# Storing the output of a small vision tower in two halves from two DMA queues

## The chip, the cores and the metric

The kernel runs on one core of one Trainium2 chip. The metric is the device time of one execution in microseconds (us), lower is better; it is given as the median of several runs. Beside it there is one profiled execution, whose span runs from the first to the last instruction.

## The reference

An input of 8 images (3 x 128 x 128) goes through a tower of two blocks of width 64. Every block adds to the 512 tokens (8 images x 64 patches) what a mixer makes of their layer norm, and then what a feed-forward part makes of the new layer norm. The first mixer is attention, the first feed-forward part a mixture of 64 experts with two per token; the second mixer is a filter over 40 earlier tokens, the second feed-forward part has two routed layers. The last lines are what the change touches:

```python
def _L1_ffn_ref(x, route_id, Wi, bi, Wr, br, Ws, bs, Wo, bo):
    ...
    h = jax.nn.relu(flat @ Wi.T + bi)
    for l in range(n_layers):
        ...
        h = jax.nn.relu(shared + routed + h)
    out = h @ Wo.T + bo
    return out.reshape(*x.shape[:-1], out.shape[-1])
...
h = h + _L1_attn_ref(_layernorm(h, axis=-1), ...)
h = h + _L1_ffn_ref(_layernorm(h, axis=-1), ...)
return h
```

The output has 8 x 64 x 64 values in float32, 128 KB.

## The kernel before

The program is written out by hand for each engine: one block with a function each for SP (`sync`), GpSimd, ScalarE (`scalar`), VectorE (`vector`) and TensorE (`tensor`). Each engine runs its function in order; semaphores that are counted up by one engine and waited for by another set the order between them. A DMA is issued in the order of the engine that issues it and counts its semaphore up by 16 when it has landed.

The 512 tokens lie as 4 chunks (`J` = 4) of 128 partitions (`P`), 64 values (`D`) each. So `h4`, the tile of the output, is 128 partitions x 4 x 64, and the output in memory has the same shape, 128 x 4 x 64: a partition's row is 1,024 B in one piece, and two chunks of it are 512 B.

SP issues all large loads at the start, then the rows of the gates for the mixture of experts (L385, up to 88 us), and then waits until `h4_ready` has been counted to 4. It stores `h4` with one DMA (L389) and waits for its landing; that is the end of its function.

At the end of the second block the four chunks go their way one after the other. TensorE makes the second routed layer of a chunk (L1066, `by_group`), VectorE adds a bias (L752), TensorE turns the chunk round (L1046, `turn_back`), ScalarE applies the relu (L563; the last chunk is done by VectorE, L762), TensorE projects it (L1075, `project_out`), and VectorE adds the kept sum to it (L756, `add_out`) and counts `h4_ready`. VectorE's own order is: additions of the chunks 0 and 1, relu of the chunk 3, additions of the chunks 2 and 3. TensorE's is: projections 0 and 1, turning of the chunk 3, projections 2 and 3. ScalarE's last instruction is the relu of the chunk 2; its function then ends. At the end of the block (L84) every engine drains and all meet.

ScalarE's queue issues three small loads in the kernel (L468, L469, L500), and no store. The names in the profile leave digits off: `h` stands for `h4` here.

Of the kernel before, what the change touches and what calls it, by code (L numbers as in the profile page):

```python
# [26 lines left out]
J = N // P  # L27
# [55 lines left out]
def build_tower(nc, I, out):  # L83
    with ExitStack() as ctx:  # L84
        def sb(name, shape, dt=F32):
            return ctx.enter_context(nc.sbuf_tensor(name, shape, dt))

        def sem(name):
            return ctx.enter_context(nc.semaphore(name))
# [8 lines left out]

        pos_table = sb("pos_table", [3, N + D])
        early = sb("early", [P, sum(c for _, c in EARLY.values())])  # L100
        late = sb("late", [P, sum(c for _, c in LATE.values())])

        def part(tile, table, name, height=None):
# [35 lines left out]
        wp = sb("wp", [P, KB, D])  # L139
        zeros = sb("zeros", [P, N], BF16)  # L140
        pos_hid = sb("pos_hid", [D + 2, N])
        pos_w2 = wide[0:D + 2, 7 * N:7 * N + D]
# [8 lines left out]
        h4 = sb("h4", [P, J, D])  # L151
# [32 lines left out]
        w2e = sb("w2e", [HID, E, D])  # L184
# [41 lines left out]
        w_gexp_old = gexp[:, :, :, :].rearrange("p h l b -> p (h l b)").rearrange("p (g l o) -> p g l o", l=NL, o=HID)  # L226


        dma = {n: sem("dma_" + n) for n in ("pos", "pos_w2", "early", "late", "wp", "qkvg", "wo", "w2e", "wi", "experts", "gates_out", "out")}
        dma_x = [sem(f"dma_x{k}") for k in range(KB // 2)]  # L230
        dma_gates = [sem(f"dma_gates{u}") for u in range(RING)]
        routed = sem("routed")
# [81 lines left out]
        h4_ready = sem("h4_ready")  # L314
# [42 lines left out]
        @block.sync  # L357
        def _(sp):

            sp.dma_start(wp[:, :, :], I["wp"]).then_inc(dma["wp"], 16)  # L360
            for k in range(KB // 2):
                sp.dma_start(patches[:, 2 * k:2 * k + 2, :], I["patches"][:, 2 * k:2 * k + 2, :]).then_inc(dma_x[k], 16)
            sp.dma_start(early[:, :], I["early"]).then_inc(dma["early"], 16)
            sp.dma_start(w_qkvg[:, :, :, :], I["qkvg"]).then_inc(dma["qkvg"], 16)
            sp.dma_start(late[:, :], I["late"]).then_inc(dma["late"], 16)

            sp.dma_start(w_experts[:, :, :, :], I["wr_t"].rearrange("h (l e) o -> h l e o", l=NL)).then_inc(dma["experts"], 16)
            for k in range(4):
                for r in range(2):
                    at = r * E // 2 + 8 * k  # L370
                    sp.dma_start(w1_two[r * D:(r + 1) * D, 8 * k:8 * k + 8, :], I["w1"][:, at:at + 8, :]).then_inc(dma_w1[k], 16)
                if k == 0:
                    for j in range(J):
                        sp.dma_start(wo_rows[j * HC:(j + 1) * HC, :, :], I["wo_diag"][j * HC:(j + 1) * HC, :, j * D:(j + 1) * D]).then_inc(dma["wo"], 16)
            sp.dma_start(w2e[:, :, :], I["w2e"]).then_inc(dma["w2e"], 16)

            sp.wait_ge(c_kept, 1)
            sp.dma_start(gates_dram.ap(), c_t[:, :]).then_inc(dma["gates_out"], 16)
            sp.wait_ge(dma["gates_out"], 16)
            for i in range(E // 2):  # L380
                u = i % RING
                if i >= RING:
                    sp.wait_ge(prod_ready, i - RING + 1)
                for r in range(2):
                    sp.dma_start(gates_sb[r * D:(r + 1) * D, u, :],  # L385
                                 gates_dram.ap()[r * E // 2 + i:r * E // 2 + i + 1, :].to_broadcast([D, N])).then_inc(dma_gates[u], 16)

            sp.wait_ge(h4_ready, J)
            sp.dma_start(out, h4[:, :, :]).then_inc(dma["out"], 16)  # L389
            sp.wait_ge(dma["out"], 16)  # L390

        @block.gpsimd
        def _(pool):
# [62 lines left out]
        def _(act):  # L456
# [104 lines left out]
            for c in range(J - 1):  # L561
                act.wait_ge(ffn_made, J * NL + c + 1)
                A(ffn_out[:, c * P:(c + 1) * P].rearrange("p (y x b) -> p y b x", b=B, x=NP),  # L563
                  bank[HID_BANKS[c]][:, 0:P].rearrange("p (y b x) -> p y b x", b=B, x=NP), ACT.Relu,
                  bias=bs[:, NL - 1:NL]).then_inc(ffn_relu, 1)

        @block.vector
        def _(dve):
# [614 lines left out]
```

## Time and profile before

| | us |
|---|---|
| median of three runs | 125.96 |
| lowest and highest of them | 125.88, 126.65 |
| the profiled execution | 126.19 |
| its span | 124.4 (124.393) |

The profiled execution's own time is 1.80 us longer than its span. In the rows below a start or a window is given in us from the beginning of the span. PE is TensorE's matmuls, PEld its weight loads, DVE is VectorE, ACT ScalarE, POOL GpSimd, SPq and ACTq the queues in which SP and ScalarE issue DMAs.

### The profile page before, as it was taken

The numbers are of one execution on the slowest core, as the hardware profiler recorded it, in microseconds if no ns is written. First come the engines' busy times: TensorE is split into PE (matmuls) and PEld (weight loads), VectorE is DVE, ScalarE is ACT, GpSimd is POOL, SyncE is SP. The second block draws the span as 40 slices with busy tenths as digits, with TensorE's granted clock in tenths as the row PEclk, the third lists the DMA queues.
The fourth block names the chain that finished last, engine by engine and source line by source line (L and its number), as shares of the span: only waits on it lengthen the run. The fifth ranks groups of instructions, "written<-read, shape, count | busy, mean of one in ns | idle before, by whom it ended". The sixth has DMA issues, their size and how long they took to land.

```text
span 124.4 us, 2961 instructions
## 1 busy us (share of the span) xinstructions
PE 115.5 (93%) x980; PEld 58.5 (47%) x985; DVE 80.2 (64%) x192; ACT 61.8 (50%) x129; POOL 50.7 (41%) x100
## 2 busy tenths in 40 slices
PE   5998899898999999999999999999998989969992
PEld 2344799894452333333232332333233753848871
DVE  0007345546558459999987998698689788462242
ACT  4201723931696857477257527735666177241240
POOL 7807629996558656667866611101110000000000
PEclk9999999999999999999999999999999999999999
DMA  4999999999400126666756777535600000000001
GB/s 104 340 425 447 427 286 221 254 277 373 173 8 0 40 76 206 200 217 202 196 171 196 201 208 204 190 113 173 172 0 0 0 0 0 0 5 5 0 5 42
DMA packets 8546, 19.14 MB, mean 154 GB/s; under 512 B 2512, under 2 KB 2960, under 8 KB 8147
## 3 DMA queue, kind: packets, MB, share of 16 engines
q1 hardware_dynamic: 8368, 18.90, 48.1%
q8 instruction: 8, 0.13, 0.5%
q10 hardware_dynamic: 163, 0.06, 0.2%
q14 instruction: 7, 0.06, 0.2%
HBM read 18.69 MB, written 0.26 MB: 152 GB/s over the span
## 4 chain that ended last, share of the span: by engine, by line
PE 75%; DVE 13%; DMA 5%; issue 2%; SPq 1%; ACT 1%; DVEq 0%
PE banks L933 25%; PE banks L947 22%; PE banks L1066 6%; PE banks L841 6%; DMA wide<-in_patches 5%; DVE wide L735 3%; PE banks L987 2%; PE banks L886 2%; PE banks L903 2%; DVE stats L593 1%; DVE centred L598 1%; DVE mean_var L596 1%; DVE wide L698 1%; DVE wide L605 1%; PE banks L1046 1%
## 5 line engine op out<-in xcount | busy, mean ns | idle before, releaser
L519 ACT ACTIVATE hb<-banks,late 128x512 f32<-128x512 f32 x60 | 36.9, 687 | 22.6 <-PE banks L933 21.9
L933 PE MATMUL banks<-x_two,w_two 64*128 64x512 f32 x128 | 32.1, 616 | 0.3
L947 PE MATMUL banks<-hb,w2e 128*64 128x512 f32 x128 | 30.4, 603 | 0.0
L698 DVE SCALAR_TENSOR_TENSOR wide<-banks,b_t,room 128x512 f32<-128x512 f32 x31 | 23.1, 746 | 4.4 <-PE banks L947 4.4
L704 DVE TENSOR_TENSOR half<-half,wide 128x512 f32<-128x512 f32 x29 | 20.4, 703 | 1.0
L933 PEld LDWEIGHTS banks<-x_two,w_two 64*128 64x128 f32 x128 | 10.9, 185 | 19.5 <-issue 11.9
L947 PEld LDWEIGHTS banks<-hb,w2e 128*64 128x64 f32 x128 | 7.9, 136 | 20.8 <-ACT hb L519 10.8
L453 POOL COPY w_two<-w_experts 128x256 f32 x16 | 6.9, 436 | 22.4 <-PE banks L933 19.7
L453 POOL COPY w_own<-w_experts 128x256 f32 x27 | 12.0, 450 | 7.4 <-issue 6.5
L436 POOL TENSOR_TENSOR w_experts<-w_experts,ws_t 128x256 f32<-128x256 f32 x16 | 11.0, 730 | 2.4 <-DMA w_experts<-in_wr_t 2.4
L775 PE MATMUL banks<-zeros 128*128 128x512 bf16 x28 | 8.9, 435 | 1.6 <-POOL zeros L408 1.3
L841 PE MATMUL banks<-mn_t,w_qkvg 128*64 128x128 f32 x128 | 7.4, 274 | 0.2 <-DVE mn_t L618 0.2
L841 PEld LDWEIGHTS banks<-mn_t,w_qkvg 128*64 128x64 f32 x128 | 7.0, 137 | 0.8 <-issue 0.8
L466 ACT ACT_TABLE_LOAD x5 | 6.4, 1283 | 1.7 <-PEq L1171 1.7
L462 ACT ACTIVATE std<-mean_var,eps 128x4 f32<-128x4 f32 x4 | 1.2, 298 | 11.2 <-DVE mean_var L596 11.2
L752 DVE TENSOR_TENSOR room<-banks,room 128x128 f32<-128x128 f32 x8 | 2.3, 292 | 6.6 <-PE banks L1066 6.6
L593 DVE BATCH_NORM_STATS2 stats<-banks 128x6 f32<-128x64 f32 x16 | 2.8, 222 | 5.4 <-PE banks L987 2.6
L611 DVE TENSOR_SCALAR half_bg<-early 128x8 f32<-128x8 f32 x1 | 0.2, 171 | 9.0 <-DMA early<-in_early 9.0
L775 PEld LDWEIGHTS banks<-zeros 128*128 128x128 bf16 x33 | 3.3, 109 | 4.1 <-POOL zeros L408 1.3
L623 DVE COPY room<-banks 128x512 f32<-128x512 f32 x3 | 2.1, 692 | 3.9 <-PE banks L841 3.9
L689 DVE TENSOR_SCALAR hb<-banks,late 128x512 f32<-128x512 f32 x4 | 3.0, 751 | 2.3 <-PE banks L933 2.1
L453 POOL COPY w_qkvg<-w_experts 128x256 f32 x8 | 3.7, 460 | 2.0 <-issue 1.6
(177 smaller groups left out, 152.5 us busy)
## 6 DMA issues: line engine op xcount, KB each, us to landing
room<-gates_dram SPq DMA_DIRECT2D x64, 128.0 KB, 3.1
w_experts<-in_wr_t SPq DMA_DIRECT2D x1, 2048.0 KB, 14.3
w_two<-in_w SPq DMA_DIRECT2D x8, 256.0 KB, 10.2
w2e<-in_w2e SPq DMA_DIRECT2D x1, 2048.0 KB, 15.1
wide<-in_patches SPq DMA_DIRECT2D x3, 512.0 KB, 5.5
w_qkvg<-in_qkvg SPq DMA_DIRECT2D x1, 1024.0 KB, 8.4
late<-in_late SPq DMA_DIRECT2D x1, 620.5 KB, 9.3
wo_rows<-in_wo_diag SPq DMA_DIRECT2D x4, 64.0 KB, 14.0
```

The costliest lines, as they stand in the source:

```text
L436: nc.gpsimd.tensor_tensor(w_experts[:, :, e, :], w_experts[:, :, e, :], ws_t[:, :, :], ALU.add).then_inc(summed, 1)
L453: nc.gpsimd.tensor_copy(routed_weights(g), w_experts[:, :, bass.ds(e, 1), :].rearrange("h l e o -> h l (e o)")).then_inc(routed, 1)
L466: A(table_turn[:, k:k + 1], eps[:, 0:1], func).then_inc(table_step, 1)
L519: A(hb[:, s % HELD, :], bank[Z_BANKS[s % QUAD]][:, :], ACT.Relu, bias=b1_t[:, expert_of(s):expert_of(s) + 1]).then_inc(h_relu, 1)
L593: count(V.bn_stats(stats[:, j, :], src[:, j // 2, j % 2, :]))
L698: V.scalar_tensor_tensor(prod[:, i % 2, :], bank[Y_BANKS[i % QUAD]][:, :], b2_t[:, i:i + 1], gates_sb[:, u, :], ALU.add, ALU.mult).then_in ...
L704: V.tensor_tensor(half[:, :], half[:, :], prod[:, i % 2, :], ALU.add).then_inc(acc_ready, 1)
L775: mm(bank[b][:, :], zeros[:, 0:P], zeros[:, :], start=True, stop=True)
L841: last = mm(bank[banks_of[h // 4]][q * D:(q + 1) * D, (h % 4) * P:(h % 4 + 1) * P], w_qkvg[:, m, h, :], moved, start=True, stop=True)
L933: last = mm(bank[Z_BANKS[(2 * i + r) % QUAD]][:, :], w1_two[rows, i, :], x2_two[rows, :], start=True, stop=True)
L947: last = mm(bank[Y_BANKS[i % QUAD]][k * D:(k + 1) * D, :], w2e[:, k * E // 2 + i, :], hb[:, (2 * i + k) % HELD, :], start=True, stop=True)
L1066: last = mm(bank[TOKEN_BANKS[c]][32 * t:32 * t + 32, 0:HID], window(l, g), routed_weights(g)[:, l, :], start=(k == 0), stop=(k == 3))
```

## The change

The store of `h4` becomes two. ScalarE, after its last relu, waits until two chunks have been added and issues a DMA for the chunks 0 and 1, with a semaphore of its own. SP waits for all four additions as before, and stores the chunks 2 and 3. After its own store has landed SP also waits for ScalarE's.

```diff
-        dma = {n: sem("dma_" + n) for n in (..., "gates_out", "out")}
+        dma = {n: sem("dma_" + n) for n in (..., "gates_out", "out", "out_first")}
...
             sp.wait_ge(h4_ready, J)
-            sp.dma_start(out, h4[:, :, :]).then_inc(dma["out"], 16)
+            sp.dma_start(out[:, J // 2:J, :], h4[:, J // 2:J, :]).then_inc(dma["out"], 16)
             sp.wait_ge(dma["out"], 16)
+            sp.wait_ge(dma["out_first"], 16)
...
                   bias=bs[:, NL - 1:NL]).then_inc(ffn_relu, 1)
+            act.wait_ge(h4_ready, J // 2)
+            act.dma_start(out[:, 0:J // 2, :], h4[:, 0:J // 2, :]).then_inc(dma["out_first"], 16)
```

## Rows read from the trace of the kernel before

**Rows 1.** The page's first lines: span, and each engine's busy us, share, instructions.

```profile
span 124.4 us, 2961 instructions
PE 115.5 (93%) x980; PEld 58.5 (47%) x985; DVE 80.2 (64%) x192; ACT 61.8 (50%) x129; POOL 50.7 (41%) x100
```

**Rows 2.** End of the chain of waits: start us, us, engine, tile, line.

```profile
120.48 0.18 PE banks L1075 x2
...
120.69 0.45 DVE h L756 x2
121.14 0.36 DVE room L762
...
121.54 0.45 PE banks L1075 x2
...
122.02 0.23 DVE h L756
```

**Rows 3.** Timeline from 120.1 us: start, us, engine, line, what [idle before].

```profile
120.52 0.49 ACT L563 ACTIVATE room<-banks,late 128x128 f32<-128x128 f32 x1 [0.62 <-PE banks L1046]
...
120.69 0.45 DVE L756 TENSOR_TENSOR h<-banks,h3b 128x64 f32<-128x64 f32 x2
...
122.27 0.36 SPq L389 DMA_DIRECT2D out<-h  x1
```

**Rows 4.** Waits of SP's queue from 118 us: total us, times, longest.

```profile
SPq L84 <- DMA out<-h: 1.4, 1, 1.4
```

**Rows 5.** Windows of the tail: us, busy of PE to POOL, clock, DMA share, GB/s.

```profile
121.14:122.27 1.13, 0.79 (x4) 0.52 (x4) 0.80 (x3) 0.00 (x0) 0.00 (x0) 1.00 0.00 0
122.27:122.63 0.36, 0.00 (x0) 0.00 (x0) 0.00 (x0) 0.00 (x0) 0.00 (x0) 1.00 0.00 0
122.63:123.10 0.47, 0.00 (x0) 0.00 (x0) 0.00 (x0) 0.00 (x0) 0.00 (x0) 1.00 0.00 0
123.10:123.60 0.50, 0.00 (x0) 0.00 (x0) 0.00 (x0) 0.00 (x0) 0.00 (x0) 1.00 0.75 262
123.60:124.03 0.43, 0.00 (x0) 0.00 (x0) 0.00 (x0) 0.00 (x0) 0.00 (x0) 0.97 0.00 0
124.03:124.39 0.36, 0.00 (x0) 0.00 (x0) 0.00 (x0) 0.00 (x0) 0.00 (x0) 0.50 0.00 0
```

**Rows 6.** DMA queue, 123.0 to 123.7 us: packets, MB, share of 16 engines.

```profile
q1 hardware_dynamic: 144, 0.13, 53.6%
```

**Rows 7.** ScalarE's DMA queue, 28.7 to 32.6 us, the load of L500.

```profile
q10 hardware_dynamic: 80, 0.03, 3.2%
```

**Rows 8.** Two issues on ScalarE's queue, by line: ns min/median/max, start us.

```profile
L468 ACTq DMA_DIRECT2D pos_table<-in_pos x1: 558/558/558, 0.8 to 0.8; - x1
...
L469 ACTq DMA_DIRECT2D wide<-in_early x1: 302/302/302, 1.3 to 1.3; - x1
```

**Rows 9.** End of the block (L84): engine, instruction, ns min/median/max, start us.

```profile
L84 ACTq DRAIN x1: 524/524/524, 120.5 to 120.5; - x1
...
L84 SPq COMPARE_BRANCH x1: 33/33/33, 124.0 to 124.0; - x1
...
L84 SPq EVENT_SEMAPHORE x1: 17/17/17, 124.3 to 124.3; - x1
```

**Rows 10.** L385; page: median us to landing; DMA busy tenths in 40 slices.

```profile
L385 SPq DMA_DIRECT2D room<-gates_dram x64: 444/596/1366, 44.1 to 87.5; - x64
...
DMA to landing us min/median/max: 2.7/3.1/3.9
...
gates_dram<-room SPq DMA_DIRECT2D x1, 128.0 KB, 2.2
out<-h SPq DMA_DIRECT2D x1, 128.0 KB, 1.7
late<-in_late ACTq DMA_DIRECT2D x1, 32.0 KB, 9.8
...
DMA  4999999999400126666756777535600000000001
```

More of the change, by code:

```diff
@@ L226, in build_tower @@
         w_gexp_old = gexp[:, :, :, :].rearrange("p h l b -> p (h l b)").rearrange("p (g l o) -> p g l o", l=NL, o=HID)
-        dma = {n: sem("dma_" + n) for n in ("pos", "pos_w2", "early", "late", "wp", "qkvg", "wo", "w2e", "wi", "experts", "gates_out", "out")}
+        dma = {n: sem("dma_" + n) for n in ("pos", "pos_w2", "early", "late", "wp", "qkvg", "wo", "w2e", "wi", "experts", "gates_out", "out", "out_first")}
         dma_x = [sem(f"dma_x{k}") for k in range(KB // 2)]
```

## The prediction, made before the changed kernel was run

> **What bounds the kernel now.** Read the first lines of the page first: TensorE is busy for 93% of a span of 124.4 us [rows 1]. That share says nothing about this change, which touches only what comes after the last matmul. So the second view is the end of the chain of waits [rows 2]. There the reader is to see a zigzag between TensorE and VectorE: two projections (L1075), two additions into `h4` (L756, shown as `h`), the relu of the last chunk (L762), two more projections, and the last addition, which starts at 122.02 and lasts 0.23, so that it ends at 122.25. The chain as printed ends there; the rest of the span is the store, in which no engine computes.
>
> Third, the timeline of the last microseconds [rows 3]. The first two additions start at 120.69 and together take 0.45: they are done at 121.14, 1.11 us before the fourth. ScalarE's last work, the relu at 120.52, ends at 121.01, so ScalarE has nothing to do when the first half is ready. SP issues the store at 122.27, 0.02 after the last addition, and the issue lasts 0.36, until 122.63.
>
> Fourth, the waits of SP [rows 4]: after the store it waits 1.4 us for its landing, so it goes on at about 122.63 + 1.4 = 124.03. Fifth, the windows split that tail [rows 5]:
>
> - 122.27 to 122.63, 0.36: the issue; no packet moves.
> - 122.63 to 123.10, 0.47: still no packet (0 GB/s).
> - 123.10 to 123.60, 0.50: the packets, 16 engines at 75% and 262 GB/s, which is 131 KB and so the whole output.
> - 123.60 to 124.03, 0.43: no packet again, and SP still waits.
> - 124.03 to 124.39, 0.36: the common end of all engines.
>
> Of the 2.12 us behind the last addition, only the 0.50 of packets depends visibly on how many bytes the last store carries. That is the stretch in which the change can gain.
>
> **The change, part by part.** *The store by SP gets half as large.* It still waits for all four additions, so it is issued at 122.27 as before; 128 rows remain, of 512 B instead of 1,024 B. The issue (0.36), the gap to the first packet (0.47) and the gap behind the last one (0.43) I carry over unchanged: the same queue, rows, engines and target.
>
> The packets: in the 0.7 us from 123.0 to 123.7, 144 packets took 53.6% of 16 engines [rows 6]. That is 0.536 x 16 x 0.7 = 6.00 us; 144 are 128 rows and 16 small completion packets, and put wholly on the rows it is 46.9 ns a row. Each engine has 8 rows: 8 x 46.9 = 0.375 us; the rest of the 0.50 is the stagger of the engines. What a 512 B row costs is bounded from both sides. The nearest row is the 32 KB load of `wi_two` on ScalarE's queue (64 rows of 512 B, 16 completion packets): 3.2% of 16 engines over 3.9 us is 2.00 us, or 31.2 ns a row [rows 7]. It goes the other way, from memory into the core, and beside other traffic, so it is a high value. If a row cost by its bytes alone, it would be 23.4 ns. So an engine saves between 8 x (46.9 - 31.2) = 0.126 and 8 x 23.4 = 0.188 us. I take 0.15, about midway: the load's row is measured, but it also holds the completion packets and disturbed rows. The outer bounds are 0 (the completion and not the bytes sets the landing) and 0.50 (all packet time goes).
>
> *The store by ScalarE is new.* Its wait for two additions is over at 121.14, and nothing is queued behind it on ScalarE except the end of the block, so no other engine waits on account of it. Two issues on ScalarE's queue took 0.30 and 0.56 us [rows 8]; it is through by about 121.16 + 0.56 = 121.72, 0.55 before SP's issue. With the same gap and packets as in the old store, its packets move from about 121.72 + 0.47 = 122.19 to 122.69 at the latest, and it lands near 121.16 + 1.7 = 122.86, or 123.06 with the longer issue. From 121.14 to 123.10 the DMA engines move nothing now [rows 5], so it meets no other transfer, and its packets are through 0.4 us before those of the second half begin. The end of the block, for which ScalarE is already waiting from about 121.04 (a drain of 0.52 from 120.5 [rows 9]), needs it only at 124.03. So this part costs nothing, with 123.82 - 122.86 = 0.96 us of cover before the second half lands; without cover, each microsecond that it is late behind that point is paid in full. VectorE's two later additions and TensorE's two later projections run beside it; neither uses a DMA queue.
>
> *SP's second wait.* At about 123.88 the other store has long landed, so SP executes one more instruction and does not stall. The rows near it are SP's semaphore instruction of 17 ns and its branch of 33 ns [rows 9]: 0 to 0.05, and I take 0.03. The new semaphore needs no engine instruction in the kernel's body.
>
> **Sum.** -0.15 (packets) + 0 (ScalarE's issue) + 0.03 (second wait) = -0.12 us. The profiled execution took 126.19 us, 124.39 of span and 1.80 around it; it becomes 126.07. It lies 0.23 above the median of the three runs, 125.96, so the median should come to 125.84; I write 125.85.
>
> **A rule that speaks against it.** The rows above show the engines idle while the first half moves and a packet stretch of 0.50 for the second [rows 5, 6]. The Trainium skill, "DMA: Bandwidth & Descriptors", section "Rules for kernel authors", says that two transfers to disjoint halves are not worth the trouble because they serialize on the same 16 engines, and that spreading DMAs over queues only saves issue time. By that rule the time is that of the rival "nothing gained" below. It presumes that both are in flight together; whether they are hangs, here, on the 1.11 us between the second and the fourth addition, and no row of before has two stores in flight.
>
> **Rivals.**
>
> *Nothing gained.* The landing is set by the slowest single row and its confirmation, or both halves are in flight together and share the engines, because ScalarE sees its semaphore a microsecond late. Then the packet stretch stays 0.50 and only SP's second wait is added: 125.96 + 0.03 = 125.99. For it: 1.26 of the 1.76 us from issue to the release of SP hold no packet at all [rows 5]. Against it: rows of half the size took about a third less in [rows 7] than in [rows 6], and an idle ScalarE has no reason to be late.
>
> *Slower: the first half lands last.* ScalarE's queue has been unused since its load of L500 in the first third of the span, and its one transfer with a measured landing took 9.8 us [rows 10]; the store would decide the end if it took more than 123.82 - 121.16 = 2.66 us. The price: with 3.9 us, the longest of the 64 loads of L385 [rows 10], it lands at 125.06 instead of 123.97, and the time is 125.96 + 1.09 + 0.03 = 127.08; with 9.8 it would be 125.96 + 6.99 + 0.03 = 132.98. To be slower by over 1% it must land later than about 4.1 us after its issue. Against it: the 9.8 us fell in the stretch where the engines were nearly full (mostly slices of 9 up to 31 us, one slice being 3.1 us [rows 10]), and the engines are now idle; this store took 1.7 in an idle stretch, and the other store to memory, of the gates, 2.2 [rows 10].
>
> *More than the packets.* If the gaps before and behind the packets also go with the bytes, half of 0.47 + 0.50 + 0.43 = 1.40 is saved: 125.96 - 0.70 + 0.03 = 125.29. For it speaks only that the gap of 0.47 might hold the making of descriptors; but there are 128 rows still.
>
> **How the numbers follow.** Forecast (a gain of about 0.1 to 0.2): 0.60. Nothing gained: 0.28. More than the packets: 0.07. First half last: 0.05, of which 0.03 over 1%. A measurement can tell about 1%, 1.26 us, from no change. The forecast, the second and the third case all lie within it, as does a landing a little late: 0.95. Faster by over 1% would need 1.26 us, more than the packets' 0.50 and nearly all of the 1.40: 0.02. Slower by over 1%: 0.03.
>
> The range: the bounds of the terms are -0.50 and +0.05, so 125.46 to 126.01. The three runs of before spread from 125.88 to 126.65, -0.08 to +0.69 about their median, which carries the upper end further than any term does. I take 125.4 to 126.4; it leaves out most of the last two rivals, some 0.1.
>
> **What would show it.** In the profile after: a DMA issue on ScalarE's queue near 121.2 with its packets near 122.0 to 122.6; SP's issue still 0.02 behind the last addition; 0.47 to the first packet; a packet stretch nearer 0.35 than 0.50; SP's wait after its issue near 1.25 instead of 1.4; no wait on ScalarE's store. I am wrong in the size if the packet stretch stays at 0.50 or either gap moves by over 0.1; I am wrong in the mechanism if SP's last wait is for ScalarE's store, if SP's issue gets longer than 0.4, or if any matmul or addition before 122.25 starts over 0.1 later than now.

## The result, and the profile after

| | before | after |
|---|---|---|
| median, first comparison (6 runs each) | 126.23 us | 127.23 us |
| lowest run | 125.88 | 127.15 |
| ratio | | 1.0091, 95% interval 1.0063 to 1.0119 |
| profiled execution | 126.19 | 127.15 |
| its span | 124.39 | 124.84 |
| time less span | 1.80 | 2.31 |

Slower by 0.9%, outside the predicted range. Three further lots (a lot is a set of runs taken together, with runs of the kernel before among them) gave for the same changed kernel 0.9994 (0.9951 to 1.0036), 1.0007 (0.9974 to 1.0039) and 0.9985 (0.9951 to 1.0020). Of three profiles taken in disturbed executions (h3_sp_three_one, h4_after_pad, k3_after) the stretches ahead of the tail are not compared below. So two questions follow: did the store do what was predicted, and where did the 0.96 us between the two profiled executions come from, which three other lots don't show?

The timeline of the end of the changed kernel (start us, us, engine, line; line numbers are 1 to 3 higher than before):

```profile
121.11 0.49 ACT L564 ACTIVATE room<-banks,late 128x128 f32<-128x128 f32 x1 [0.62 <-PE banks L1049]
...
121.28 0.45 DVE L759 TENSOR_TENSOR h<-banks,h3b 128x64 f32<-128x64 f32 x2
...
121.76 0.38 ACTq L568 DMA_DIRECT2D out<-h  x1
...
122.62 0.22 DVE L759 TENSOR_TENSOR h<-banks,h3b 128x64 f32<-128x64 f32 x1 [0.26 <-PE banks L1078]
122.87 0.36 SPq L389 DMA_DIRECT2D out<-h  x1
```

ScalarE issues 0.03 after the second addition (121.73), SP as before just behind the last (122.84). Compare the last addition's start with [rows 2]: 122.62 against 122.02. The kernel is already 0.60 late before the second half of the output is stored; no edit is ahead of that point but ScalarE's wait and its one DMA issue, on a queue that was idle. The windows of the tail, from the last addition to the end of the span, cut at about the same events as [rows 5] (us, busy of PE to POOL, clock, DMA share, GB/s), and the wait of SP:

```profile
122.87:123.22 0.35, 0.00 (x0) 0.00 (x0) 0.00 (x0) 0.00 (x0) 0.00 (x0) 1.00 0.12 31
123.22:123.70 0.48, 0.00 (x0) 0.00 (x0) 0.00 (x0) 0.00 (x0) 0.00 (x0) 0.89 0.00 0
123.70:124.08 0.38, 0.00 (x0) 0.00 (x0) 0.00 (x0) 0.00 (x0) 0.00 (x0) 0.50 0.58 173
124.08:124.45 0.37, 0.00 (x0) 0.00 (x0) 0.00 (x0) 0.00 (x0) 0.00 (x0) 0.50 0.00 0
124.45:124.84 0.39, 0.00 (x0) 0.00 (x0) 0.00 (x0) 0.00 (x0) 0.00 (x0) 0.50 0.00 0
```

```profile
SPq L84 <- DMA out<-h: 1.1, 1, 1.1
```

The first window holds the last packets of ScalarE's half, which end at 123.00; between 123.22 and 123.70 nothing moves, and the second half's packets take 0.35 (first at 123.73, last at 124.08) instead of 0.51 (123.13 to 123.64). From the end of the last addition to the end of the span there are 2.00 us instead of 2.15 (the prediction's 2.12 counts from the issue). The packet times of both traces and the instruction with which SP goes on (at 124.00 before, 124.45 after) split that tail alike: issue 0.36 and 0.36, gap to the first packet 0.50 and 0.50, packets 0.51 and 0.35, from the last packet to SP's going on 0.36 and 0.37, common end 0.39 and 0.39. Only the packets got shorter. And over 0.7 us, as in [rows 6]:

```profile
q1 hardware_dynamic: 144, 0.07, 31.5%
```

0.315 x 16 x 0.7 = 3.53 us, 27.6 ns for each of the 128 rows of 512 B, against 46.9 for 1,024 B: 8 x 19.3 = 0.154 us less on each engine, the whole of the shorter tail.

The profiled executions differ by 0.96 us, which splits at VectorE's first copy (it waits for the first matmuls, and these for the patches), at the last addition's end and at the span's end:

| stretch | before | after | difference |
|---|---|---|---|
| start to VectorE's first copy | 9.66 | 10.43 | +0.77 |
| from there to the last addition's end | 112.58 | 112.41 | -0.17 |
| tail | 2.15 | 2.00 | -0.16 |
| time less span | 1.80 | 2.31 | +0.51 |

The store gained what it should; the loss is at the start, where the change has no edit, and behind the end of the span. Theory S says of the start that the patches (the input, loaded by three DMAs of 512 KB) land at a different time in each execution, whatever the store; its rival R says that a store on ScalarE's queue makes the next start late. Of the end, theory C says that one more instruction on ScalarE costs time; its rival Q says that the use of the queue does, and its rival N that it is chance.

In the start the chain is: DMA, matmul, copy. The changed kernel's timeline there:

```profile
9.22 1.08 PE L815 MATMUL banks<-wide,wp 128*64 128x256 f32 x8 [0.17 <-DMA wide<-in_patches]
...
10.43 0.42 DVE L618 COPY room<-banks 128x256 f32<-128x256 f32 x1 [0.45 <-PE banks L815]
```

### The profile page after: what moved, and what is told of

It reads as the page before. It is cut to its first block, busy times and chain, and to the rows that moved or that the text cites. A ratio compares the mean times of both kernels' runs of the same rounds, so it can differ in the third digit from the quotient of the medians.

```text
span 124.8 us, 2968 instructions
## 1 busy us (share of the span) xinstructions
PE 116.0 (93%) x985; PEld 58.4 (47%) x985; DVE 80.4 (64%) x192; ACT 61.7 (49%) x129; POOL 51.2 (41%) x100
## 4 chain that ended last, share of the span: by engine, by line
PE 76%; DVE 13%; DMA 6%; issue 2%; SPq 1%; ACT 1%; DVEq 0%
PE banks L936 25%; PE banks L950 22%; PE banks L1069 6%; PE banks L844 6%; DMA wide<-in_patches 6%; DVE wide L738 3%; PE banks L990 2%; PE banks L889 2%; PE banks L906 2%; DVE stats L596 1%; DVE centred L601 1%; DVE mean_var L599 1%; DVE wide L701 1%; PE banks L1049 1%; PE banks L795 1%
## 5 line engine op out<-in xcount | busy, mean ns | idle before, releaser
L778 PE MATMUL banks<-zeros 128*128 128x512 bf16 x33 | 9.9, 425 | 1.3 <-POOL zeros L409 1.3
L454 POOL COPY w_qkvg<-w_experts 128x256 f32 x8 | 4.3, 538 | 1.5 <-issue 1.3
```

What stands on the lines that cost most here:

```text
L454: nc.gpsimd.tensor_copy(routed_weights(g), w_experts[:, :, bass.ds(e, 1), :].rearrange("h l e o -> h l (e o)")).then_inc(routed, 1)
L778: mm(bank[b][:, :], zeros[:, 0:P], zeros[:, :], start=True, stop=True)
```

## The experiments

**Repeats, and one edit at a time.**

> The kernel before, unchanged, for a second profile of it. Theory S (the start: the loads of the patches land at a different time in every execution, and the store has nothing to do with it): its span varies by 0.5 us or more between executions, and the time of the first additions of VectorE moves with it. Theories Q (the store on ScalarE's queue costs time around the span) and C (one more instruction on ScalarE or SP costs time around the span): ratio 1.000 within 0.003, 1.8 us between span and time, and no load of instructions after the span.

> The changed kernel, unchanged, for a second profile of it. Theories Q and C: 0.9% slower again, of which about 0.5 us lie outside the span; the tail behind the last addition 0.14 us shorter than before (2.00 against 2.14). Theory S: the loss shrinks to below 0.3% if the loads happen to land as in the kernel before.

The kernel before came out at a ratio of 0.9984 (0.9933 to 1.0036), with its first copy at 10.02 and a tail of 2.15; the runs of the kernel before in this lot had a median of 127.11 us, 1.1 above the three known before the prediction. The changed kernel: 0.9994, first copy 10.35, tail 2.01, and 1.88 between time and span. The tail repeats to 0.01 us; the loss does not.

> The store is the one of before, by SP alone; ScalarE only waits for the additions before it ends, with one more instruction than before and no DMA. Theory C: slower by 0.5 us or more, about 126.7, with time and span 2.3 apart. Theory Q: as before, 126.2. Theory S: as before but for the start.

```diff
                   bias=bs[:, NL - 1:NL]).then_inc(ffn_relu, 1)
+            act.wait_ge(h4_ready, J // 2)
+            act.wait_ge(token_kept, NL * J)
```

Ratio 0.9996 (0.9948 to 1.0045), tail 2.15, first copy 9.86, but 2.14 us between time and span, with no DMA on ScalarE's queue at the end. That speaks against Q. What is behind the span shows in a window of the DMA queues that reaches beyond it, here from 124 us of the first profile of the changed kernel:

```profile
q14 instruction: 1, 0.01, 0.3%
```

And the windows around it:

```profile
126.50:126.95 0.45, 0.00 (x0) 0.00 (x0) 0.00 (x0) 0.00 (x0) 0.00 (x0) 0.50 0.00 0
126.95:127.39 0.44, 0.00 (x0) 0.00 (x0) 0.00 (x0) 0.00 (x0) 0.00 (x0) 0.50 0.06 19
```

One load of 8 KB of instructions, 2.1 us behind the span's end. In the profile of before there is none. The measured time ends with it: the first computing instruction starts at 0.24, and 127.39 - 0.24 = 127.15, the time of that execution. In e1_act_waits the load ends at 127.30, and the time is 127.06.

> Two halves as in the change, both issued by SP, the first when two additions are done; ScalarE as before. Theory Q (it is ScalarE's queue): the tail is 0.14 us shorter and nothing is lost, 126.1, ratio 0.999. Theory C with SP's instructions as the cause, or a theory that a store of two halves costs it: slower by 0.5 to 1.0 us as in the change.

```diff
-            sp.wait_ge(h4_ready, J)
-            sp.dma_start(out, h4[:, :, :]).then_inc(dma["out"], 16)
+            sp.wait_ge(h4_ready, J // 2)
+            sp.dma_start(out[:, 0:J // 2, :], h4[:, 0:J // 2, :]).then_inc(dma["out_first"], 16)
+            sp.wait_ge(h4_ready, J)
+            sp.dma_start(out[:, J // 2:J, :], h4[:, J // 2:J, :]).then_inc(dma["out"], 16)
             sp.wait_ge(dma["out"], 16)
+            sp.wait_ge(dma["out_first"], 16)
```

Ratio 0.9972 (0.9925 to 1.0020), tail 1.99, no load behind the span of the profile. One queue gives the same shorter tail as two: SP's first issue is through long before the second is due.

**The start, and both halves in flight.**

> The changed kernel once more, against another lot of runs of the kernel before. Theory S (the loss lay in the start, where the loads land differently in each execution): the ratio lies within 0.995 and 1.005, and in the profile the tail behind the last addition is 2.00 us again. Theory R (a store on ScalarE's queue at the end makes the next start later by about 0.5 us): ratio 1.004 to 1.009, and VectorE's first copy at 10.3 us or later, as in both profiles of the changed kernel so far (10.43, 10.35), against 9.49 to 10.02 in the four without a store on that queue.

Ratio 1.0007, tail 1.99, and the earliest first copy of all profiles, against R:

```profile
8.17 1.08 PE L815 MATMUL banks<-wide,wp 128*64 128x256 f32 x8 [0.21 <-DMA wide<-in_patches]
...
9.38 0.42 DVE L618 COPY room<-banks 128x256 f32<-128x256 f32 x1 [0.47 <-PE banks L815]
```

> The kernel before, with SP waiting until the three loads of the patches have landed before it issues any other large load. Theory S: the patches land earlier (no other load beside them) and with less spread, first copy of VectorE below 9.2 us, and the spread of the times gets smaller. If the later loads are then late, the kernel is 1 to 3 us slower; else the same or faster.

> The changed kernel with the same wait as f2_quiet_before. Theory S: first copy of VectorE within 0.2 us of that of f2_quiet_before, and the time 0.1 to 0.2 us below it. Theory R: first copy 0.5 us later, and the time 0.3 to 0.5 us above it.

```diff
+            for k in range(KB // 2):
+                sp.wait_ge(dma_x[k], 16)
             sp.dma_start(early[:, :], I["early"]).then_inc(dma["early"], 16)
```

Ratios 1.0277 (1.0240 to 1.0315) and 1.0240 (1.0195 to 1.0285). The expectation missed: the last packet of the patches landed at 8.77 and 8.93 us, no earlier than beside the other loads (8.02 and 8.82 in the first two profiles), so the kernel's own later loads don't explain the spread of the start. These two traces, in which at that time only patches move, show where the spread lies, here f3_quiet_after:

```profile
6.00:7.00 1.00, 1.00 (x7) 0.55 (x8) 0.00 (x0) 0.00 (x0) 0.00 (x0) 1.00 0.84 340
8.00:8.93 0.93, 0.85 (x8) 0.48 (x8) 0.00 (x0) 0.00 (x0) 0.00 (x0) 1.00 0.05 22
```

From 6 to 7 us most of the 16 engines are busy; from 8.00 on the share is 0.05, about that of one engine of 16. The last six packets of the patches, of 0.16 us each, follow one another there at a distance of 0.15 to 0.16. The trace doesn't number the engines, but this looks like one engine that is behind the others and decides when the patches have landed (in f2_quiet_before two until 8.5 us, then one). The trace of the changed kernel has the same row of single packets, from 7.73 to 8.82; f1_after, with the earliest start, has its last packet at 7.75. The first copy is no measure here, as VectorE first waits for `early`. Both kernels got about 3 us slower, as `early` then lands late. Tails 2.15 and 1.99; the changed one had again a load of instructions behind its span (2.42 between time and span), the other not (1.80).

> The changed kernel, but ScalarE waits for all four additions, so that both halves are in flight together. If the halves share the engines (the rival in which nothing is gained): tail 2.15 us, as with one store, and packets over 0.50 us. If the bytes of each queue move side by side without loss: 2.00 us, as in the change. By theory R it starts late as the changed kernel does.

```diff
-            act.wait_ge(h4_ready, J // 2)
+            act.wait_ge(h4_ready, J)
             act.dma_start(out[:, 0:J // 2, :], h4[:, 0:J // 2, :]).then_inc(dma["out_first"], 16)
```

Tail 2.32, worse than either answer and 0.17 longer than one store; the ratio, 1.0030 (0.9989 to 1.0070), doesn't tell it. Both issues start together, and the packets of both, in the two windows below, take 0.58 (124.49 to 125.07) where the halves apart take 0.35 each and the single store 0.51:

```profile
123.63 0.36 SPq L389 DMA_DIRECT2D out<-h  x1
123.63 0.40 ACTq L568 DMA_DIRECT2D out<-h  x1
```

```profile
124.00:124.48 0.48, 0.00 (x0) 0.00 (x0) 0.00 (x0) 0.00 (x0) 0.00 (x0) 1.00 0.00 0
124.48:125.08 0.60, 0.00 (x0) 0.00 (x0) 0.00 (x0) 0.00 (x0) 0.00 (x0) 1.00 0.72 219
```

ScalarE's packets begin 0.16 behind SP's and end 0.12 behind them, and SP's last wait is for ScalarE's half. Over the 0.8 us from 124.4 the two queues' packets took as much time as they do apart:

```profile
q1 hardware_dynamic: 144, 0.07, 27.3%
q10 hardware_dynamic: 144, 0.07, 26.7%
```

Together that is 0.54 x 16 x 0.8 = 6.9 us, 27 ns for each of the 256 rows, as for a half alone, against 6.0 us for the 128 long rows of the single store [rows 6]. So 256 short rows on the same engines are simply more work; 0.06 more of the longer tail is that SP wakes for ScalarE's half and then executes the other wait, which is no longer hidden. This is the rule of the Trainium skill that the prediction weighed, "DMA: Bandwidth & Descriptors", "Rules for kernel authors": halves in flight together run on the same engines and serialize. Its row speaks of halves of the partitions, while each half here has all 128 partitions and half of their columns. The trace agrees in that the halves share the engines (0.58 and not 0.35); the change escapes it by the 1.11 us between its two issues.

**The late load of instructions.** ScalarE's program has 178 instructions before and 179 in the change, as the expectations below count them; the trace has 185 and 186 rows of ScalarE, and 187 in e1_act_waits, a wait and a branch more than before.

> The kernel before with 8 more instructions on ScalarE near its start (waits that are over already), the store unchanged. Theory C (a longer ScalarE program has one 8 KB load of instructions more; with one instruction more it falls behind the end of the kernel and the time is counted to its end): 14 loads of 8 KB on queue 14 in the trace instead of 13, the additional one earlier than in e1_act_waits, before the span's end and so without cost: 1.8 us between span and time; or, if what decides is only that the program is longer, again behind the span with 2.1 to 2.4. Theory N (the late load is chance and has nothing to do with ScalarE's length): 13 loads, 1.8. Tail 2.15 in both.

```diff
+            for _ in range(16):
+                act.wait_ge(table_step, 1)
             act.wait_ge(pos_made, 1)
```

(The 16 waits make 8 instructions: 193 rows of ScalarE.) The additional load came, and it came inside the span, as theory C has it. The page's DMA queues:

```profile
q14 instruction: 8, 0.07, 0.2%
```

It was 7 before. The windows find it at 112.3 us, beside running matmuls, and time and span are 1.80 apart; the ratio is 1.0039 (0.9990 to 1.0089):

```profile
112.30:112.40 0.10, 0.10 (x12) 0.10 (x7) 0.00 (x0) 0.00 (x0) 0.00 (x0) 1.00 0.27 82
```

> The changed kernel with the 8 instructions of h1_act_pad on ScalarE. Theory C: 14 loads, the additional one before the span's end; 1.88 between span and time; tail 2.00; no run with the 0.45. Theory N: as the changed kernel, a load behind the span in about half of the profiles.

The same: the load at 114.0, 1.90 between time and span, tail 2.00; ratio 0.9984 (0.9932 to 1.0037).

> The changed kernel with one DMA and one wait of ScalarE moved to SP (the load for the second half of wi_two), so that ScalarE has 178 instructions as in the kernel before and SP 95. Theory C: 13 loads, none behind the span, 1.80 to 1.90 between span and time; tail 2.00; time 0.05 to 0.15 us below before and never the 0.45 above it. Theory N: a load behind the span can come here too.

```diff
-            act.wait_ge(dma["late"], 16)
-            act.dma_start(wi_two[D:P, :], I["late"][0:D, WI_AT:WI_AT + HID]).then_inc(dma["wi"], 16)
...
             sp.dma_start(w2e[:, :, :], I["w2e"]).then_inc(dma["w2e"], 16)
+            sp.wait_ge(dma["late"], 16)
+            sp.dma_start(wi_two[D:P, :], I["late"][0:D, WI_AT:WI_AT + HID]).then_inc(dma["wi"], 16)
```

No additional load in the profile, 1.88 between time and span, tail 2.00; ratio 1.0006 (0.9958 to 1.0054), so no gain that can be told.

The profiles are one execution each. Every run has its time and its span on record, and these say more. In the 18 profiles time and span are 2.14 to 2.42 apart where a load is late and 1.80 to 1.91 where none is, so 2.1 us is taken as the divide (e1_act_waits is left out, as most of its runs lie at 2.0 to 2.1 and the divide doesn't part them):

| kernels | runs | of them 2.1 us or more between time and span | the same, of the runs that enter the ratios |
|---|---|---|---|
| the kernel before (e0_before and the four lots' runs) | 141 | 27 | 15 of 103 |
| the changed kernel (after, e0_after, f1_after, k3_after) | 43 | 27 | 20 of 33 |
| ScalarE with as many instructions as before, the output in two stores (e2_sp_both, k4_sp_both, h2_after_fewer, h3_sp_three_one) | 48 | 16 | 7 of 32 |
| 8 instructions more on ScalarE (h1_act_pad, h4_after_pad, k1_pad_before, k2_pad_after) | 48 | 0 | 0 of 36 |

So theory C holds in part only. With 8 instructions more the late load never shows. But by this sign it comes in the kernel before too, in 27 of 141 runs, and in the changed kernel it is frequent, 27 of 43. The store on ScalarE's queue is not what decides: with it, h2_after_fewer had the sign in 3 of 12 runs, and h4_after_pad and k2_pad_after in none of 24. The expectation for h2_after_fewer, "never the 0.45 above it", missed in these 3 runs (none of them enters its ratio), and that for k4_sp_both below, no such load, in 6 of 12, though both their profiles have none. Whether two stores bring it more often than one with as many instructions on ScalarE (16 of 48 against 27 of 141) isn't shown.

**A smaller last piece.**

> SP issues both stores, the first of chunks 0 to 2 after three additions, the second of chunk 3 alone: 128 rows of 256 B. If a row goes by its bytes (27 ns at 512 B, 18 at 256 B), an engine saves another 8 x 9 ns and the tail is 1.92 instead of 1.99. If rows below 512 B cost more to write: 2.0 to 2.3. If the first store, issued 0.51 us before the second, is still moving when the second starts: 2.05 to 2.15.

```diff
-            sp.wait_ge(h4_ready, J)
-            sp.dma_start(out, h4[:, :, :]).then_inc(dma["out"], 16)
+            sp.wait_ge(h4_ready, J - 1)
+            sp.dma_start(out[:, 0:J - 1, :], h4[:, 0:J - 1, :]).then_inc(dma["out_first"], 16)
+            sp.wait_ge(h4_ready, J)
+            sp.dma_start(out[:, J - 1:J, :], h4[:, J - 1:J, :]).then_inc(dma["out"], 16)
             sp.wait_ge(dma["out"], 16)
+            sp.wait_ge(dma["out_first"], 16)
```

Tail 1.91, by the bytes. In the 0.42 us of the second store's packets:

```profile
q1 hardware_dynamic: 148, 0.03, 36.5%
```

0.365 x 16 x 0.42 = 2.45 us, 19 ns a row of 256 B (the 148 hold four last packets of the first store, so it is a little high). Smaller rows are dearer by the byte (19 ns for 256 B against 27.6 for 512 B) but not dearer each. Taken without the completion packets, the rows of 256, 512, 768 (the first store here) and 1,024 B took 17.6, 26.5, 36.6 and 45.8 ns, nearly a line of about 9 ns and 9 more for each 256 B. The first store's last packet ends at 125.32, just before the second's first at 125.38; there was no room left. Ratio 0.9993 (0.9950 to 1.0037): the shortest tail of all, and still nothing that the time shows.

**Does the queue make the start late?** After the runs above the first copies looked as if it might: 10.35 to 10.74 in four of five profiles with a store on ScalarE's queue, 9.49 to 10.02 in five without.

> The kernel before with the 8 instructions of h1_act_pad on ScalarE, once more, as the partner of k2_pad_after. Theories R and S alike: no load of instructions behind the span, tail 2.15 us, first copy of VectorE between 9.4 and 10.1 us; ratio within 0.996 and 1.004.

> The changed kernel with the same 8 instructions: only the store differs from k1_pad_before. Theory R: first copy of VectorE at 10.3 us or later, time 0.3 to 0.5 us above k1_pad_before (ratio to it 1.003 to 1.004). Theory S: first copy anywhere between 9.4 and 10.8 us, time within 0.4 us of k1_pad_before and by the tail 0.15 us below it; tail 2.00.

> The changed kernel once more. Theory R: first copy at 10.3 us or later. Theory S: anywhere between 9.4 and 10.8. By theory C a load of instructions behind the span in about half of the profiles, with 2.1 to 2.4 us between span and time, else 1.8 to 1.9. Tail 2.00.

> Both halves by SP once more. Theory R: first copy below 10.1 us, time 0.4 to 0.5 us below k3_after. Theory S: first copy anywhere between 9.4 and 10.8 us. By theory C no load of instructions behind the span. Tail 1.99.

| run | store on ScalarE's queue | first copy | tail | ratio |
|---|---|---|---|---|
| k1_pad_before | no | 10.59 | 2.17 | 0.9990 (0.9956 to 1.0024) |
| k2_pad_after | yes | 10.14 | 2.00 | 0.9987 (0.9944 to 1.0029) |
| k3_after | yes | not compared | 2.00 | 0.9985 (0.9951 to 1.0020) |
| k4_sp_both | no | 10.46 | 1.99 | 1.0056 (1.0020 to 1.0092) |

The profile of k3_after had the late load again (2.32 between time and span). Theory R falls as it was put, a start that is 0.5 us late each time: with the late load out of the way in both, the kernel with ScalarE's store started 0.45 earlier than the one without, and its ratio is not higher. The start of k1_pad_before, 10.59, lies even outside what both theories expected of it. A small shift stays possible, as the first copies with the store still lie later in the median (10.4 against 9.9); the spans speak against one of 0.5. In the three further lots the changed kernel's runs below 129 us had spans that were 0.13, 0.18 and 0.12 us shorter in the mean than those of the kernel before, each uncertain by about 0.4; a start 0.5 us late would have made them longer, in spite of the shorter tail. SP's two halves, without ScalarE's queue, started at 10.46 here and at 9.49 in e2_sp_both. And this one kernel, unchanged, came out at 0.9972 in one lot and at 1.0056 in another: 0.84% apart, nearly the 0.91% of the first comparison, with intervals that only touch. So lots differ by more than the interval of one lot says.

## Why the prediction was right in its mechanism and wrong in its time

- **What bounds the end**: right. Every piece of the tail but the packets came out as it was before, to 0.01 us. The prediction's windows had cut the two gaps a little off, 0.47 and 0.43 where the packets give 0.50 and 0.36; the sum doesn't use them.
- **Packets, -0.15**: measured 0.154 by the rows and 0.15 to 0.16 by the tail, in eight profiles with ScalarE's issue ahead of SP's (1.99 to 2.01) against six with the single store (2.15 to 2.17). The value was taken midway between two bounds, so its closeness is partly luck.
- **ScalarE's store at nothing, landing near 122.86**: the store itself cost nothing. It landed 1.6 us after its issue at 121.76, near 123.36, 1.09 before SP's own (cover forecast: 0.96). But the part was costed as a DMA and not as an instruction. With one more instruction on ScalarE the trace shows a load of 8 KB of instructions behind the span in 4 of 7 profiles (after, e1_act_waits, f3_quiet_after, k3_after), in none of 7 with as many instructions as before, and in all 4 with 8 more inside the span. By the runs' times and spans the late load is frequent in the changed kernel (27 of 43 runs) and rarer in the kernel before (27 of 141), so one instruction more changes how often it comes, as far as these lots tell. In the mean, time and span are 2.14 us apart instead of 1.93: 0.21 lost, which about cancels the 0.15 that the packets gain.
- **SP's second wait, +0.03**: measured 0. SP executes the wait for ScalarE's half first, at 123.36, while its own half is still in flight, and not second as the prediction had it:

```profile
L391 SPq EVENT_SEMAPHORE  x1: 17/17/17, 123.4 to 123.4; - x1
```

- **Sum, 125.85, and the range to 126.4**: here the prediction failed. The failed step is the one from the tail to the time: it carried the 1.80 us around the span and the start of the profiled execution over as constants, a term of nothing without a reason, and took the upper end from three runs. In the profile after, the time around the span was 2.31 (+0.51, the late load) and the first copy at 10.43 (+0.77). Of the first comparison's six runs four stood 2.29 to 2.35 us above their spans, the other two 1.84 and 1.92, so four of six probably paid the late load; only one of them has a trace, and it did. The start is a spread and no constant: the first copy lay between 9.38 and 10.74 in the profiles with comparable starts (10.90 in h4_after_pad, which is not compared), on either side of the change. The stretch from there to the last addition varied too, from 112.41 to 113.06. Over all runs the kernel before had medians of 126.23, 127.11, 126.53, 126.80 and 126.77 in five lots. A range for one lot's median had to reach beyond 127.1 for this alone. How much of the 1.00 us between the medians of the first comparison each cause made stays open, as the spans of its runs of the kernel before aren't on record.
- **The chances**: 0.95 within 1% stands. Over all four lots of the changed kernel, 1.0091, 0.9994, 1.0007 and 0.9985, nothing beyond 1% is seen, and a gain of 0.15 us (0.12%) lies far below what a lot tells.
- **The rivals**: none was the cause. *Nothing gained* needed both halves in flight; f4_together made that so and lost 0.17. *More than the packets* is out, as both gaps stayed. *First half last* occurred only in f4_together.
- **Its signs**: the packet stretch of 0.35, SP's issue of 0.36 and the order of the landings came as named. One sign of a wrong mechanism came too: the additions started 0.60 later. The stretches put that down to the start (+0.77), which differed as much between kernels without the change, and not to the store.

What stays open: why the last packets of the patches come one at a time, and up to 1.4 us later in one execution than in another, also with no other large load beside them; and what decides, in the kernel before as in the changed one, whether a load of instructions comes late. That it is ScalarE's own program which is loaded is inferred from the runs that lengthen only this program (e1_act_waits, h1_act_pad, k1_pad_before), and not shown. No version was shown to beat the kernel before; h3_sp_three_one has the shortest tail, 0.24 us less, with no instruction added to ScalarE.

## What to carry to other kernels

Storing the finished part of an output early shortens the end by the packets of that part alone, here 0.15 of 2.15 us; the issue, the two gaps around the packets and the common end stay, so the gain is bounded by the window with packets in it. It was had where the first part's packets were through before the last part's began (123.00 and 123.73 in the change, 125.32 and 125.38 in h3_sp_three_one), and lost where both moved at once; one queue did as well as two. Before believing a difference of 1% of a short kernel, split it by stretches in the trace and repeat the lot: the stretch with the edit repeated to 0.02 us here, while the start moved by 1.4 us, the middle by 0.65 and the time behind the span by 0.6 us. And look at the spread of every stretch before carrying it over in a forecast, also of the time outside the span.

## What the runs showed of the hardware that was not expected

- A load of 8 KB of instructions can add to the time without a trace inside the span: it came 1.8 to 2.1 us behind it, lasting 0.44 to 0.58 us, and the measured time ended with that load in all four cases (its end less 0.24 us). With one instruction more on ScalarE the sign of it was in 27 of 43 runs instead of 27 of 141. With eight more the load was inside the span in all four profiles, and none of 48 runs had the sign.
- Two stores issued at the same moment from two queues took 0.58 us of packets, more than the 0.51 of one store of the same bytes, and the tail was 0.17 us longer.
- A store's row of 256, 512 and 1,024 B took 19, 27.6 and 46.9 ns, completion packets included.
- The landing of three loads of 512 KB was set by packets that came one at a time at the end (a share of 0.05 of 16 engines from 8.00 to 8.93 us in f3_quiet_after), with the last one at 7.75 to 9.12 us in the profiles compared.
- The Trainium skill, "DMA: Bandwidth & Descriptors", "Specifications", says that transfers below 512 B are not at line rate, as a read-modify-write is made. By the byte the 256 B rows were indeed dearer by 1.4 times (2 x 19 against 27.6 ns); a loss beyond that would have shown in the tail of 1.91 us, and didn't. The step from 512 to 256 B is no dearer by this trace than that from 1,024 to 512.
